# ScalarE instead of TensorE writes the score mask into PSUM in a windowed-attention stack

## The edit

In `layers`, the mask is written into banks 4 and 5 by a ScalarE activation (`place_mask`, a copy of the broadcast `lmask`) instead of the two identity products. `place_mask(i + 1)` stands in ScalarE's turn behind `take_mixed(i - 1, 1)` and ahead of `square_qk(i + 3, 1)`, and takes over the wait for the mixed values to have been read. TensorE waits for a new count, `mask_placed`, and these waits, with those for the placed q and k, now stand ahead of the eighth product of `transpose_q` instead of ahead of the mask. The score products go on adding to what is in the bank. So that they add to what ScalarE wrote, two mask products stand once at the head of each call, and in `mix` only the first product into a bank starts a new sum. The causal stages are not touched.

```diff
@@ -928,10 +928,11 @@
 
                 first = call * DEPTH
                 lin = sem("l_in")
+                written = sem("l_written")
                 IN = {n: sem("l_" + n) for n in ("wq_in", "wk_in", "sc_in", "wv_in", "w1_in", "w2_in")}
                 N = {n: sem("l_" + n) for n in (
                     *(what + of for what in "qk" for of in ("_ready", "_squared", "_summed", "_read", "_rotated", "_unit", "_turned", "_placed")),
-                    "sd_done", "rmax_done", "rn_done", "s_ready", "mx_done", "s_read", "exp_done", "sum_done", "rl_done", "p_done", "p_turned", "p_placed",
+                    "sd_done", "rmax_done", "rn_done", "mask_placed", "s_ready", "mx_done", "s_read", "exp_done", "sum_done", "rl_done", "p_done", "p_turned", "p_placed",
                     "xw_ready", "xw_done", "y_ready", "y_read_a", "y_read_v", "g_ready", "g_read", "mh_ready", "mh_read", "tables_done",
                     "mean_ready", "centred", "squared", "var_ready", "dev_done", "rstd_done", "diag_done", "spread_ready", "scaled", "xn_done",
                     "gate_ready", "a_ready", "gelu_done", "h_done", "w2_ready", "out_done")}
@@ -1084,6 +1085,13 @@
                                                                src[:, x * P:(x + 1) * P], ident[:])
                                 last.then_inc(N[what + "_turned"], 1)
 
+                            def scores_may_start(t):
+                                if t < 0:
+                                    return
+                                pe.wait_ge(*done("mask_placed", t + 1))
+                                pe.wait_ge(*done("q_placed", t + 1))
+                                pe.wait_ge(*done("k_placed", t + 1))
+
                             def transpose_q(t):
                                 if not 0 <= t < tiles:
                                     return
@@ -1094,7 +1102,12 @@
                                 if t % TILES in (4, 5) and t - 3 >= 0:
                                     pe.wait_ge(*done("mh_read", 4 * (t // TILES) + 2 * (t % TILES - 3)))
                                 pe.wait_ge(*done("q_unit", t + 1))
-                                turn_over("q", qkn[:, 0, :])
+                                for x in range(8):
+                                    if x == 7:
+                                        scores_may_start(t - 1)
+                                    last = nc.tensor.transpose(ps[:, 2 + x // 4, (x % 4) * P:(x % 4 + 1) * P],
+                                                               qkn[:, 0, x * P:(x + 1) * P], ident[:])
+                                last.then_inc(N["q_turned"], 1)
 
                             def transpose_k(t):
                                 if not 0 <= t < tiles:
@@ -1129,17 +1142,8 @@
 
                                 if not 0 <= t < tiles:
                                     return
-                                if t >= 2:
-                                    pe.wait_ge(*done("y_read_a", 2 * t - 2))
-                                    pe.wait_ge(*done("y_read_v", 2 * t - 2))
-                                elif t:
-                                    pe.wait_ge(*done("s_read", t))
-                                pe.wait_ge(*done("q_placed", t + 1))
-                                pe.wait_ge(*done("k_placed", t + 1))
-                                for x in range(2):
-                                    nc.tensor.matmul(ps[:, 4 + x, :], identb[:],
-                                                     lmask[:, t % QT, :].unsqueeze(1).to_broadcast([P, 8, 2 * WIN]),
-                                                     start=True, stop=False, skip_group_check=True)
+                                if t + 1 >= tiles:
+                                    scores_may_start(t)
                                 for h in range(LH):
                                     e = 64 * (h % 2)
                                     for w in range(4):
@@ -1166,7 +1170,7 @@
                                         ww = 2 * half + w
                                         rows = slice(64 * e, 64 * e + 64)
                                         last = nc.tensor.matmul(ps[:, 4 + e, w * 256:(w + 1) * 256], xw[rows, t % 2, ww, :],
-                                                                ptl[rows, :, 32 * ww:32 * ww + 32], start=True, stop=True)
+                                                                ptl[rows, :, 32 * ww:32 * ww + 32], start=w == 0, stop=True, skip_group_check=True)
                                 last.then_inc(N["y_ready"], 1)
 
                             def project(i, part):
@@ -1305,6 +1309,9 @@
                                 other(i)
                                 output(i)
 
+                        for x in range(2):
+                            last = nc.tensor.matmul(ps[:, 4 + x, :], identb[:], lmask[:, 0, :].unsqueeze(1).to_broadcast([P, 8, 2 * WIN]), start=True, stop=True)
+                        last.then_inc(written, 1)
                         program(0, BEFORE, False)
                         with pe.Fori(0, DEPTH - 1) as L:
                             program(L, TURNS, False)
@@ -1322,6 +1329,19 @@
                                 act.wait_ge(*done("qk"[a] + "_ready", t + 1))
                                 act.wait_ge(*done("qk"[a] + "_summed", t))
                                 nc.scalar.activation(sq[:, a, :].rearrange("p (x n) -> p x n", x=2), ps[:, 0:2, :], ACT.Square).then_inc(N["qk"[a] + "_squared"], 1)
+
+                            def place_mask(t):
+                                if not 0 <= t < tiles:
+                                    return
+                                if t >= 2:
+                                    act.wait_ge(*done("y_read_a", 2 * t - 2))
+                                    act.wait_ge(*done("y_read_v", 2 * t - 2))
+                                elif t:
+                                    act.wait_ge(*done("s_read", t))
+                                else:
+                                    act.wait_ge(written, call + 1)
+                                nc.scalar.activation(ps[:, 4:6, :].rearrange("p e (g j) -> p (e g) j", j=2 * WIN),
+                                                     lmask[:, t % QT, :].unsqueeze(1).to_broadcast([P, LH, 2 * WIN]), ACT.Copy).then_inc(N["mask_placed"], 1)
 
                             def place_q(t):
                                 if not 0 <= t < tiles:
@@ -1425,6 +1445,7 @@
 
                             for i in turns:
                                 take_mixed(i - 1, 1)
+                                place_mask(i + 1)
                                 square_qk(i + 3, 1)
                                 place_q(i + 2)
                                 take_head_weights(i, 0, 0)
```

## The program it belongs to

```python
def local_attention(q, k, v):            # 16 heads of 64, window 32
    bq = q.reshape(b, h, nw, w, d)
    bk2, bv2 = (look(bk), look(bv))      # each window and the one before it: 64 keys
    ...
    mask = (it < jb) | (it > jb + w) | (jb == -1)
    sim = jnp.einsum('bhwie,bhwje->bhwij', bq, bk2) * QK_SCALE
    sim = jnp.where(mask, -jnp.finfo(sim.dtype).max, sim)
    attn = jax.nn.softmax(sim, -1)
    out = jnp.einsum('bhwij,bhwje->bhwie', attn, bv2)
    return out.reshape(b, h, n, d)

def attn_layer(x, Wqkv, qs, ksc, Wo):    # q and k: l2norm, scales, rotary tables
    ...
    out = local_attention(q, k, v)
    return out.transpose(0, 2, 1, 3).reshape(b, n, INNER) @ Wo

def ffn_layer(x, g, bln, W1, b1, W2, b2):
    xn = (x - mu) / jnp.sqrt(var + 1e-05) * g + bln
    a, gate = jnp.split(xn @ W1 + b1, 2, -1)
    return a * gelu(gate) @ W2 + b2

for i in range(DEPTH):                   # DEPTH = 6
    x = attn_layer(shift_tokens(x), ...) + x
    x = ffn_layer(shift_tokens(x), ...) + x
```

## Where the time went without the edit

| | us |
|---|---|
| median of three runs | 5068.25 (5065.19 to 5075.82) |
| the profiled execution | 5069.97 |
| its span | 5068.2 |
| TensorE busy in the span | 4611.6 (91%) |
| VectorE busy | 3758.7 (74%) |
| ScalarE busy | 3280.8 (65%) |
| GpSimd busy | 2201.0 (43%) |
| mask products, line 1140, 384 of them | 114.3 |

### Profiler output for the unedited kernel

The page is one execution under the profiler, slowest core; times in us unless marked ns, Lnnn a source line. Parts: engine busy times, 40 slices in busy tenths (PEclk is TensorE's granted clock), DMA queues, the critical chain, the costliest instruction groups (busy, mean ns, idle before and its releaser), DMA issues. The chain is left out here.

```text
span 5068.2 us, 123490 instructions
## 1 busy us (share of the span) xinstructions
PE 4611.6 (91%) x50168; PEld 2728.4 (54%) x50168; DVE 3758.7 (74%) x5802; ACT 3280.8 (65%) x5283; POOL 2201.0 (43%) x1271
## 2 busy tenths in 40 slices
PE   5999989869999999999999499789999999999997
PEld 2333334336666666666666234256666666666664
DVE  4877777258888888888887287278888887888884
ACT  1666666437777777777776146367777777777774
POOL 1111000046656565565654010166556565656551
PEclk5999999779999999999999679699999999999998
DMA  3221120000000000000000220000000000000000
GB/s 79 42 41 34 31 36 3 2 32 10 10 15 10 5 21 2 19 7 15 10 6 2 48 41 2 32 10 10 2 15 10 15 10 15 10 2 24 2 6 9
DMA packets 70041, 87.85 MB, mean 17 GB/s; under 512 B 22533, under 2 KB 44289, under 8 KB 68865
## 3 DMA queue, kind: packets, MB, share of 16 engines
q1 hardware_dynamic: 67720, 76.41, 6.5%
q10 hardware_dynamic: 1728, 3.15, 0.3%
HBM read 65.11 MB, written 13.63 MB: 16 GB/s over the span
## 5 line engine op out<-in xcount | busy, mean ns | idle before, releaser
L1077 PE MATMUL ps<-l_wqk,l_xa 128*128 128x512 f32 x1536 | 768.3, 623 | 51.7 <-DVE l_rs L1523 40.2
L674 DVE TENSOR_REDUCE a_pm<-ps 128x1 f32<-128x512 f32 (+3 forms) x912 | 561.7, 657 | 204.2 <-PE ps L568 199.1
L1184 PE MATMUL ps<-l_yb,l_mh 128*128 128x256 f32 x3072 | 709.8, 381 | 0.0
L772 ACT ACTIVATE a_pt<-ps 128x512 f32<-128x512 f32 x864 | 475.2, 600 | 328.0 <-PE ps L574 325.9
L1480 POOL TENSOR_TENSOR l_pn<-l_pe,l_rl 128x1024 f32<-128x1024 f32 x192 | 365.2, 1902 | 616.0 <-DVE l_rl L1561 616.0
L1184 PEld LDWEIGHTS ps<-l_yb,l_mh 128*128 128x128 f32 x3072 | 564.3, 190 | 71.5 <-issue 2.4
L1324 ACT ACTIVATE l_sq<-ps 128x1024 f32<-128x1024 f32 x384 | 389.9, 1015 | 317.4 <-PE ps L1077 317.4
L1523 DVE TENSOR_TENSOR l_rs<-ps,l_tab 128x512 f32<-128x512 f32 x768 | 491.0, 681 | 0.0
L1077 PEld LDWEIGHTS ps<-l_wqk,l_xa 128*128 128x128 f32 x1536 | 277.0, 194 | 384.5 <-issue 337.1
L1471 POOL TENSOR_TENSOR l_qkn<-l_rc,l_rn 128x1024 f32<-128x1024 f32 x192 | 386.4, 2013 | 203.3 <-DVE l_rn L1541 203.3
L1463 POOL TENSOR_TENSOR l_rc<-l_rc,l_rs 128x1024 f32<-128x1024 f32 x192 | 451.5, 2352 | 41.5 <-DVE l_rs L1523 41.5
(11 more groups left out here) (222 smaller groups left out, 8771.5 us busy)
## 6 DMA issues: line engine op xcount, KB each, us to landing
l_wqk<-in_lWqkv SPq DMA_DIRECT2D x24, 512.0 KB, 3.6
scratch<-a_parts SPq DMA_DIRECT2D x12, 768.0 KB, 4.2
a_qs<-scratch SPq DMA_DIRECT2D x72, 128.0 KB
a_ks<-scratch SPq DMA_DIRECT2D x60, 128.0 KB
l_wvt<-in_lWvT SPq DMA_DIRECT2D x12, 512.0 KB, 5.0
l_wo<-in_lWo SPq DMA_DIRECT2D x12, 512.0 KB, 7.2
l_w<-in_lW SPq DMA_DIRECT2D x12, 341.0 KB, 2.9
scratch<-b_parts SPq DMA_DIRECT2D x4, 768.0 KB, 4.9
```

Of the source, the lines that this page charges most:

```text
L674: nc.vector.tensor_reduce(to, src, AX.X, ALU.max).then_inc(s1_free, 1)
L772: nc.scalar.activation(pt[:, K % 3, n - GROUPS[k][0], :], ps[:, 3 + N2 % 3, :], ACT.Exp).then_inc(s2_free, 1)
L1077: last = nc.tensor.matmul(ps[:, x, :], xa[:, u, o:o + P], wqk[:, a * INNER + x * CH:a * INNER + (x + 1) * CH], start=True, stop=True)
L1184: last = nc.tensor.matmul(ps[:, 6, 0:2 * P], mh[:, h, :], yb[:, n % 2, h, :], start=h == 0, stop=h == LH - 1, skip_group_check=True)
```

## On the chip

Run time went down by 0.92%.

The changed kernel took 5027.68 us in the median (four executions, 5020.38 to 5032.39), the kernel before in the same comparison 5071.82. The ratio is 0.9908, with a 95% interval of 0.9896 to 0.992: about 44 us faster. The forecast was 5015 with a range of 4985 to 5062. So sign and size came out, at some 10 us less gain. The profiled execution took 5031.75 us, its span is 5030.0.

The account below looks back on a forecast made before the run. Bound: a TensorE-ScalarE circle, with VectorE's path to the exponentials next. Four turns gain 1.21 us, 48 groups 58; less 4 at loop returns and 1 at call heads, net 53 us: median 5015, range 4985 to 5062.

Parts of the forecast that it names:

- The circle and its second path: Each turn: TensorE from MLP to turning of k, then ScalarE to Gelu; VectorE's path to the exponentials caps the gain.
- A: First turn of each group of four, with LayerNorm scaling and a Gelu; forecast to gain 0.12 us, capped by VectorE.
- B: Second turn of the group, with a Gelu; forecast to gain 0.23 us, capped by VectorE's subtraction before the exponentials.
- The products removed: 384 identity mask products on TensorE, two per tile; scores move up 0.43 us, full value 192 x 0.43 = 83 us.
- C: Third turn of the group, with a Gelu; VectorE's slack 0.48 us, so the 0.43 us were to pass whole.
- The write added: One ScalarE activation per tile into PSUM, taken as 1.06 us, upper end 2.1; room 1.16 us before queued work moves.
- D: Fourth turn, LayerNorm mean and output product, no Gelu; 0.52 less 0.05 us slack, so 0.43 us were to pass.
- The loop returns and the ends: Eight layer-loop returns where VectorE's copy starts 2 us late: 0.52 us lost each, 4 us; heads of calls some 1 us.
- The pairs: The two turns at each of the eight loop returns, summed; 288.0 us before, 291.2 after the change.
- All of it arrives: Rival: every turn keeps the full 0.43 us, time 4985, or 4966 with 0.53; chance 0.08.
- The write longer than its room: Rival: ScalarE's write over 1.16 us delays the square; 1.2-1.6 us 0.12, no change near 1.8 us 0.07, long write 0.08.
- The sequencer without its lead: Rival: TensorE, let go later, is bound by issuing 64 score products; each turn 1.1 us longer, about 5280; chance 0.04.

## Afterwards

### Why the prediction held, point by point

**The circle and its second path: right.** TensorE, then ScalarE, then TensorE bound the turn, and VectorE's path left A 0.12 and B 0.23 us. A gained 0.12 and B 0.24; the wait for Gelu took up the rest; and taking the maxima off VectorE's path gave A and B the full 0.43. The experiments show this cause, it is not only argued.

**The products removed: right.** C gained 0.43. The gap at the change of tile shape stayed, now behind the turning of q: 0.97 us from turning to scores, against 0.87 for eight turnings of 0.109. No run moves the waits without removing the products, but the waits had nothing to give: in the kernel before TensorE stood 1.5 us in all ahead of the 384 mask products.

**The write added: right.** It took 1.03 us; I had taken 1.06 and feared up to 2.1. In ordinary turns it costs nothing, shown from both sides: with the write added to the kernel before, and with the mask taken out of the changed one. Its length stayed under the room of 1.16 us.

**D: a term too large.** I set the 0.52 us between VectorE's read of k and the first product of the projection against the 0.43. But the weight load that leads the product waits for that read as well, and it starts earlier. Weight loads of TensorE, the kernel before:

```profile
1913.77 0.30 PEld L1077 LDWEIGHTS ps<-l_wqk,l_xa 128*128 128x128 f32 x2
```

and the changed kernel:

```profile
1913.11 0.30 PEld L1078 LDWEIGHTS ps<-l_wqk,l_xa 128*128 128x128 f32 x2
```

It stood 0.42 us behind the read (1913.35) and stands 0.05 behind it now (1913.06): room for 0.37, and 0.37 was gained. The row of products that it heads now takes 1.95 us, not 1.88. With or without maxima it is the same. That is 0.06 x 48 = 3 us of the forecast.

**The loop returns and the ends: a term too small.** The step priced only the late square and what follows it on VectorE, 0.52 us each, 4 us in all. The same return in the changed kernel (VectorE, two rows of ScalarE, three of TensorE):

```profile
3984.24 0.76 DVE L1592 COPY l_yb<-ps 128x256 f32<-128x256 f32 x2 [2.24 <-issue]
...
3985.09 1.03 ACT L1343 ACTIVATE ps<-l_lmask 128x1024 f32<-128x1024 bf16 x1 [2.64 <-DVE l_yb L1592]
3986.05 1.01 ACT L1331 ACTIVATE l_sq<-ps 128x1024 f32<-128x1024 f32 x1
...
3986.17 0.33 PE L1108 MATMUL ps<-ident,l_qkn 128*128 128x128 f32 x1 [0.96 <-ACT ps L1343]
3986.43 1.49 PE L1150 MATMUL ps<-l_kt,l_qt 64*32 64x64 f32 x128
3988.03 1.09 PE L1084 MATMUL ps<-ident,l_qkn 128*128 128x128 f32 x8
```

The late copy pushes the write, and TensorE stands 0.96 us for it ahead of the eighth turning. I had worked that wait out for B (half a microsecond to spare) and not for the return, where the copy is 2 us late. The view of line 1343 counts those who waited:

```profile
who waited for it (us, times):
  PEld ps L1108: 9.4, 10
  PE ps L1108: 7.0, 10
```

Ten waits of 192, 7.0 us on TensorE. Eight of them stand at the returns, 0.24 to 0.97 us each and 4.9 in all; the other two, 2.1 us, stand near the end of each call, and the last scores of the two calls wait 1.8 us more for the mask. For the ends the prediction had no term. The pairs lost 3.2 + 3.9 = 7.1 us instead of 4. With D's 3 us this takes the forecast's 53 to 47, and the layers gained 47.9; the ends, some 3 us, and the stalls that only the kernel before had, some 3 us the other way, happen to cancel.

**The rest of the distance** between 47.9 and the measured 44 is within the measurement: the 95% interval of the ratio is 41 to 53 us. What lies outside the layers also varies: the first scores come at 1082.1 to 1093.5 us in the thirteen profiles, although no kernel touched what stands ahead of them, and the pairs differ by some 3 us between two executions of the changed kernel.

**The rivals.** All of it arrives: fell, by the caps of A, B and D. The write longer than its room: did not occur, and its mechanism is real, with the turning point at about 1.5 us, not 1.8. The sum for it left out the same wait of TensorE. The sequencer without its lead: fell. The scores take 1.49 us as before, and at the return above, where TensorE is let go only at 3986.12, the turning of k still starts at 3988.03, 1.9 us later for 64 score products. The Trainium skill (TensorE: Matmul & The Clock Gate, section "Wait — 56ns, not 53.3ns?") gives about 62 ns per product for hardware decoding off, an estimated 4.0 us for 64. The trace stays well under that; no row tells whether hardware decoding is off here.

### What to carry to other kernels

A full engine that is one half of a circle gives back what you take from it only up to the slack of the next path into the same meeting point; read that slack turn by turn, and from the first instruction that waits, weight loads included. When a wait is moved, price it in the odd turns too, above all where its releaser is known to come late. An engine with a gap just ahead of where its result is wanted does the work for nothing in ordinary turns, as long as its work is no longer than the gap: here 1.03 us in 1.16. And an idle time that a timeline calls issue may be a wait for instructions: look at the instruction queue's packets before calling it unexplained.

### What had not been expected of the hardware

Writing 128x1024 into PSUM from a bf16 mask, each value broadcast to several columns, takes ScalarE 1027 ns, about as long as reading as much from PSUM (1013 ns) and a little less than SBUF to SBUF (1058 ns).

TensorE's stops at loop returns move with code and with transfers: taking the mask out of the kernel altogether made four of the sixteen turns at the eight returns 2.7 to 7.4 us longer, and a later weight transfer took part of it away again. They end 1.2 to 1.6 us after an instruction packet has landed, so they are waits for instructions; why the packet comes in time in one kernel and late in another is not shown. The kernel without a mask is 21 us slower than the change, half of the change's gain. A comparison of whole times alone would have shown the write as a gain over no write.
